# Gate and up weights kept in arriving order, their stationary blocks read with a step of four

## The edit

Gate and up weights stay in the order in which they arrive, `(k, i)` with the four members of a group side by side. The casts and subtractions run over adjacent elements, and the matmul's stationary operand takes every fourth column, starting at `r`, which is a step of 16 bytes. GpSimd's split of such a piece becomes one instruction in place of two only where the raw view has three dimensions, as it now has.

```diff
-        wg_hi, wg_lo = sb("wg_hi", [P, A, KC, R, P], F32R), sb("wg_lo", [P, A, KC, R, P], F32R)
-        wu_hi, wu_lo = sb("wu_hi", [P, A, KC, R, P], F32R), sb("wu_lo", [P, A, KC, R, P], F32R)
+        wg_hi, wg_lo = sb("wg_hi", [P, A, KC, R * P], F32R), sb("wg_lo", [P, A, KC, R * P], F32R)
+        wu_hi, wu_lo = sb("wu_hi", [P, A, KC, R * P], F32R), sb("wu_lo", [P, A, KC, R * P], F32R)
...
         def by_member(k):
-            return stage_as(k, "p (k j r) -> p k r j", k=KC, r=R)
+            return stage_as(k, "p (k i) -> p k i", k=KC)
...
                     for j, (hi, lo) in enumerate(((wg_hi, wg_lo), (wu_hi, wu_lo))):
                         for c in range(KC):
-                            last = product(pj[r % 2][:, j * T:(j + 1) * T], hi[:, a, c, r], lo[:, a, c, r],
+                            last = product(pj[r % 2][:, j * T:(j + 1) * T], hi[:, a, c, r::R], lo[:, a, c, r::R],
                                            xt_hi[:, c], xt_lo[:, c], c == 0, c == KC - 1)
```

## What the kernel has to compute

```python
def _sparsify_2to4(h):
    B, S, I = h.shape
    g = h.reshape(B, S, I // 4, 4)
    a = jnp.abs(g)
    _, idx = jax.lax.top_k(a, 2)
    pos = jnp.arange(4)
    mask = (pos == idx[..., 0:1]) | (pos == idx[..., 1:2])
    return (g * mask.astype(g.dtype)).reshape(B, S, I)
...
h = jax.nn.silu(jnp.einsum('bsh,hi->bsi', x, w_gate)) * jnp.einsum('bsh,hi->bsi', x, w_up)
h_sparse = _sparsify_2to4(h)
return jnp.einsum('bsi,ih->bsh', h_sparse, w_down)
...
xn = _layernorm(x, axis=-1)
x = x + attn(xn, w_aq, w_ak, w_av, w_ao) + ffn(xn, w_gate, w_up, w_down)
```

## The kernel as it stood

| | before |
|---|---|
| median of 3 runs | 337.29 us (336.16 to 337.74) |
| profiled execution, own time | 337.77 us |
| its span | 336.0 us |
| TensorE matmul busy | 303.6 us (90%), 2,132 instructions |
| TensorE weight load busy | 278.1 us (83%), 2,132 instructions |
| VectorE busy | 274.5 us (82%) |
| ScalarE busy | 187.3 us (56%) |
| GpSimd busy | 152.7 us (45%) |

### One profiled run, no edit

The page is one execution under the profiler, slowest core; times in us unless marked ns, Lnnn a source line. Parts: engine busy times, 40 slices in busy tenths (PEclk is TensorE's granted clock), DMA queues, the critical chain, the costliest instruction groups (busy, mean ns, idle before and its releaser), DMA issues.

```text
span 336.0 us, 6088 instructions
## 1 busy us (share of the span) xinstructions
PE 303.6 (90%) x2132; PEld 278.1 (83%) x2132; DVE 274.5 (82%) x432; ACT 187.3 (56%) x455; POOL 152.7 (45%) x115
## 2 busy tenths in 40 slices
PE   1849999499989999989999999989999999989795
PEld 0749789499978998979988998979988998978784
DVE  4698887958999696987999696987999696987851
ACT  3838986547542566476552566476552566476521
POOL 0797797334375434334175434334174534334022
PEclk9978999789999999999999999999999999999999
DMA  7955132302000210013000210013000110023010
GB/s 234 357 142 189 64 126 73 117 2 62 2 0 3 63 66 0 2 63 94 0 0 0 62 63 0 0 63 94 0 0 0 62 63 0 0 63 94 2 63 31
DMA packets 17086, 19.52 MB, mean 58 GB/s; under 512 B 2992, under 2 KB 13744, under 8 KB 17072
## 3 DMA queue, kind: packets, MB, share of 16 engines
q1 hardware_dynamic: 17072, 19.34, 18.4%
HBM read 18.22 MB, written 1.11 MB: 58 GB/s over the span
## 4 chain that ended last, share of the span: by engine, by line
PE 32%; issue 27%; POOL 20%; DVE 16%; ACT 2%; DMA 2%; POOLq 0%; SPq 0%; DVEq 0%; ACTq 0%
PE banks L896 8%; PE banks L898 7%; PE banks L897 7%; POOL ot_lo L366 5%; POOL qt L349 5%; PE banks L1038 4%; POOL kt L349 3%; POOL kt_lo L355 3%; DVE heads_t L713 2%; POOL q L360 2%; DVE rot L669 2%; PE banks L1001 2%; DMA ident<-in_identity_dram 2%; DVE rot L668 1%; DVE qt L670 1%
## 5 line engine op out<-in xcount | busy, mean ns | idle before, releaser
L349 POOL TENSOR_TENSOR qt<-qt,rot 128x512 f32<-128x512 f32 x32 | 41.5, 1297 | 67.0 <-DVE qt L670 66.8
L366 POOL TENSOR_TENSOR ot_lo<-heads_t,ot_hi 128x512 fp32r<-128x512 f32 x32 | 41.6, 1312 | 60.4 <-ACT ot_hi L473 60.4
L466 ACT CAST pt_hi<-banks 128x512 fp32r<-128x512 f32 x48 | 28.1, 589 | 31.8 <-PE banks L1001 31.3
L713 DVE TENSOR_TENSOR heads_t<-banks,inv_row 128x512 f32<-128x512 f32 x32 | 36.5, 1152 | 5.7 <-PE banks L898 5.7
L896 PE MATMUL banks<-wo_hi,ot_hi 128*128 128x256 f32 x128 | 37.4, 292 | 1.8 <-POOL ot_lo L366 1.8
L896 PE MATMUL banks<-xt_hi,wq_hi 128*128 128x256 f32 x128 | 37.5, 293 | 0.5 <-DVE kt L670 0.5
L720 DVE TENSOR_TENSOR hid<-banks,hid 128x256 f32<-128x256 f32 x32 | 13.6, 424 | 29.5 <-ACT hid L480 29.4
L445 ACT ACTIVATE p<-banks,neg_max 128x128 f32<-128x128 f32 x64 | 22.6, 367 | 25.8 <-DVE neg_max L682 25.7
L898 PE MATMUL banks<-wo_hi,ot_lo 128*128 128x256 f32 x128 | 36.0, 281 | 0.0
L897 PE MATMUL banks<-wo_lo,ot_hi 128*128 128x256 f32 x128 | 36.0, 281 | 0.0
L897 PE MATMUL banks<-xt_lo,wq_hi 128*128 128x256 f32 x128 | 36.0, 281 | 0.0
(11 more groups left out here) (118 smaller groups left out, 951.6 us busy)
## 6 DMA issues: line engine op xcount, KB each, us to landing
inv_row<-inverse_rows SPq DMA_DIRECT2D x16, 512.0 KB, 3.7
x_sb<-in_L_attn_x_dram SPq DMA_DIRECT2D x4, 256.0 KB, 6.8
wd<-in_L_ffn_w_gate_dram SPq DMA_DIRECT2D x2, 512.0 KB, 6.1
inv_row<-in_L_attn_w_aq_dram SPq DMA_DIRECT2D x2, 512.0 KB, 6.5
wd<-in_L_ffn_w_down_dram SPq DMA_DIRECT2D x1, 1024.0 KB, 4.9
stage<-in_L_attn_w_ao_dram SPq DMA_DIRECT2D x2, 512.0 KB, 3.5
out_dram<-x_sb SPq DMA_DIRECT2D x4, 256.0 KB, 4.1
p<-in_L_attn_w_ak_dram SPq DMA_DIRECT2D x1, 512.0 KB, 3.9
```

The costliest lines, as they stand in the source:

```text
L349: pool.tensor_tensor(target, target, rot[:, i], ALU.add).then_inc(rope_done, 1)
L366: pool.tensor_tensor(ot_lo[:, t], heads_t[:, t], ot_hi[:, t].bitcast(F32), ALU.subtract).then_inc(o_ready, 1)
L713: dve.tensor_tensor(heads_t[:, t], tp[(5 * g + 3 + t) % 2].rearrange("p (h q) -> p h q", h=H), inv_row[:, g % 2].rearrange("p q (t h) -> p ...
```

## Timing with the edit

New time over old: 1.1051, so slower.

The changed kernel takes 372.62 us (median of 4 runs, 371.79 to 372.9) against 337.2 us before (median of 4 runs): ratio 1.1051, 95% interval 1.1019 to 1.1083, so 35 us slower. The profiled execution's span went from 336.0 to 371.1 us. TensorE's matmul busy time went from 303.6 to 343.7 us with the same 2,132 matmuls, while ScalarE and GpSimd became less busy (187.3 to 184.5 and 152.7 to 150.4 us).

What follows compares the result with a forecast made beforehand. Bounds were TensorE's first-batch wait for split weights and, in every batch, 384 back-to-back gate and up blocks in all, loads fitting within 117 ns. The sum was 337.3 - 2 + 31, about 366 us, range 334 to 382 us.

Steps and rivals of the forecast that it cites:

- Splits: In the weight splits on ScalarE and GpSimd, removing the step-of-four reads was to save 2 us in the first batch.
- The load: In gate and up, a stepped weight load was to hold the array 213 to 260 ns, pitch about 0.22 us.
- The sum: 384 gate and up blocks x 0.107 us is 41 us; a quarter vanishes in GpSimd and VectorE waits, leaving 31 us.
- The other side: Rival: stepped weight loads stay hidden behind the previous matmul's 117 ns, about 335 us; chance 0.32 for faster by over 0.5%.

## Review

### Why the prediction was right, and where its sizes were off

The forecast was 366 us (334 to 382), slower by over 0.5% with 0.54; measured were 372.6 us.

**The main cause.** The stationary blocks of gate and up are read with a step of four fp32 elements, and such a load no longer fits behind the matmul before it. With the step alone taken back to one (which puts other hidden units into the blocks), and the splits left as changed, the kernel took 335.5 us instead of 372.6: 37.1 us are the step's. The pitch of the 384 gate and up matmuls is 0.233 us with the step and 0.118 us without, where the pitch is the time from one matmul's start to the next.

**Splits, forecast as a gain of 2 us.** Right in mechanism and nearly in size. The casts fell by the 1.05 us that was said (2,112 to 1,042 ns). GpSimd saved 0.7 us a piece instead of 0.5, the first up piece went from 3.7 to 2.8 us where 2.5 was said, and the first gate product started 2.2 us earlier. Of that, 1.5 us is left at the end, by the medians of the kernel with the step taken back; a part of it may be the clock's (see the last section).

**The load, forecast to hold the array for 213 to 260 ns.** Right in size: the pitch, which the load now sets, is 233 ns. The argument was that TensorE's read would halve its rate, as ScalarE's does for the same step. The factor of two came true in the pitch, but in part by luck. With adjacent columns it is the matmul that sets the 0.118 us (with 512 moving columns in place of 256 it is 0.23 us), so no run shows how long such a load takes by itself, nor that its rate was halved. For the same reason no run shows the 213 ns, or the growth by 0.107 us that the sum used; both amount to doubling a load of 107 ns with adjacent columns. What the runs show is a finer thing: a price of about 1.8 ns for each 16 bytes touched. In kernels that differ by the step alone, steps of two, three, four and eight touched 64, 96, 128 and 128 such stretches and gave pitches of 0.120, 0.176, 0.233 and 0.241 us. That it is the number of stretches, and not the step as such or the distance, is shown by the step of two, which cost 1.4 us (337.0 us against 335.5 with adjacent columns), of three, whose 355.4 us had been worked out ahead from the price of 1.82 ns (355 us), and of eight, which cost about what four did (374.7 us). Steps of three and eight ran once each.

The Trainium skill, "SBUF — State Buffer", section "Specifications (TRN2)", states that SBUF, the on-chip memory in which the weights lie, has 16-byte lines, that at least two hits per line are needed for full bandwidth, and that each cross to a new line pays a penalty. The runs agree: a step of two fp32 elements hits each line twice and the pitch stayed at 0.120 us; a step of three hits it 1.33 times and the pitch was 0.176 us. The Trainium skill, "TensorE: Matmul & The Clock Gate", section "LDWEIGHTS (loading the stationary operand)", gives about columns / 1.2 in ns for a load; an estimate from that for 128 columns is 107 ns. The pitches of 0.118 and 0.120 us leave room for such a load at steps of one and two; for a step of four the measured 0.233 us decides.

**The sum, 41 us in the pitch, of which a quarter was said to vanish in waits for GpSimd and VectorE.** Here the size was off, and this makes nearly all of the 6.6 us by which the forecast was low. The pitch grew by 0.115 and not 0.107 us, 384 x 0.115 is 44.2 us, and 37.1 us of it arrived: a sixth vanished. In a pass of the loop 96 x 0.115 is 11.0 us and 9.9 us arrived. About half of the difference is one sequence of 24 gate and up matmuls that had contained a wait of 0.45 us for VectorE before (it took 3.64 us, against 2.85 for the others), and that grew by 2.08 us instead of some 2.65; a smaller part is the first load of a sequence, hidden where a matmul of 512 columns stands ahead. The three passes of the loop so account for about half of the 7 us that vanished, and the first batch for most of the rest: between its first gate product and 52 us, TensorE waited 2.9 us for VectorE and ScalarE in the kernel with the step taken back, and 0.3 us in the changed kernel. TensorE was so near to being the limit everywhere in the loop that there was little else to absorb it: its waits on other engines from 140 to 215 us added up to 2.2 us before the change.

**The other side, 335 us with the load hidden.** It was given 0.32 and didn't come. It would have been nearly right for a step of two: that kernel took 337.0 us. Before the run, no row showed a load with a step, so the trace couldn't settle it.

### What to carry to other kernels

In these runs a weight load was free only as long as it fitted behind the matmul before it. A matmul of 256 moving columns leaves it 0.118 us: enough for 64 stretches of 16 bytes (0.117 us by an estimate from 1.82 ns each; the pitch was 0.120 us), and not for 96 (0.176 us). When a layout must be shuffled, put the strided access where it runs once (a split of 1,024 elements cost 1.05 us more on ScalarE), not into a weight load that runs 384 times. If a stationary operand must be strided, count the 16-byte stretches that its columns touch, and put it behind a longer matmul: behind 512 columns the same load cost nothing visible.

### What the runs showed that was not expected

The price of the strided load does not follow TensorE's clock. In the first batch the granted clock is at half, 1.2 GHz, during the first gate and up products of both kernels, which follow waits of TensorE of 4.1 us before the change and 2.9 us after it; it fell while TensorE waited. Windows of the kernel before, and then of the kernel after (us; busy time and count of PE, PEld, DVE, ACT and POOL; granted clock, DMA share, GB/s):

```profile
23.00:28.00 5.00, 5.00 (x24) 5.00 (x24) 4.99 (x9) 2.10 (x2) 4.71 (x4) 0.50 0.78 244
```

```profile
21.00:26.50 5.50, 5.50 (x24) 5.42 (x24) 5.47 (x10) 2.26 (x3) 4.65 (x4) 0.50 0.79 249
```

The matmuls in these windows, in the timeline of the kernel before, and then of the kernel after:

```profile
23.68 0.41 PE L896 MATMUL banks<-xt_hi,wg_hi 128*128 128x256 f32 x1
23.89 0.41 PE L897 MATMUL banks<-xt_lo,wg_hi 128*128 128x256 f32 x1
24.10 0.41 PE L898 MATMUL banks<-xt_hi,wg_lo 128*128 128x256 f32 x1
```

```profile
21.59 0.44 PE L896 MATMUL banks<-xt_hi,wg_hi 128*128 128x256 f32 x1
21.82 0.43 PE L897 MATMUL banks<-xt_lo,wg_hi 128*128 128x256 f32 x1
22.06 0.43 PE L898 MATMUL banks<-xt_hi,wg_lo 128*128 128x256 f32 x1
```

With adjacent columns the pitch was 0.21 us at half clock and 0.118 us at full clock. With the step of four it was 0.235 us at half and 0.233 us at full clock. So at half clock the step cost only some 0.02 us a matmul, and the dear part is the time at full clock. The kernel with a step of three shows the same from the other side. Its pitch was 0.176 us at full clock, and in its stretch at half clock (22.2 to 25.4 us) it was 0.213 us, that of adjacent columns, as here the matmul is longer than the load:

```profile
24.79 0.41 PE L898 MATMUL banks<-xt_hi,wg_lo 128*128 128x256 f32 x1
25.00 0.41 PE L896 MATMUL banks<-xt_hi,wg_hi 128*128 128x256 f32 x1
25.21 0.41 PE L897 MATMUL banks<-xt_lo,wg_hi 128*128 128x256 f32 x1
```

In the profiled execution with the step taken back, the clock was still full from 20 to 28 us (1.00 in both halves of it), with the same 2.9 us wait ahead of it, and the first 24 gate and up matmuls took 3.53 us instead of the 5.26 us before the change. Why the drop differs between these executions stays open, and so does how much of the 1.5 us gained by that kernel is the clock's.

ScalarE's cast paid 2.06 ns an element at the step of 16 bytes (2,112 ns for 1,024 elements) and TensorE's load 1.82 ns a column, so the two engines come out close to each other there.
